# Graph network on one core: the flags of the source-ordered records made inside the update stage

**Profile.** How to read it: one execution, slowest core, us unless ns; L and a number is a source line. 1 busy time by engine, 2 the same in 40 slices (tenths; PEclk the granted TensorE clock), 3 DMA queues, 4 the chain that set the end, 5 groups by cost and what they waited for, 6 DMA issues and landing times. The chain is left out here.

```text
span 5363.9 us, 59937 instructions
## 1 busy us (share of the span) xinstructions
PE 3283.6 (61%) x11618; PEld 1803.2 (34%) x11618; DVE 3443.5 (64%) x11169; ACT 2319.2 (43%) x5207; POOL 2293.4 (43%) x1913
## 2 busy tenths in 40 slices
PE   4777888886466488483222533332332379999998
PEld 1223444444144244242112522222322333333333
DVE  6994555554476677686445644334545458888888
ACT  2334667665477345252542220001332345555554
POOL 3556556531566153351432527777888810000000
PEclk9997777776588699796555655555555589999999
DMA  2002333332233122122765943434333322222221
GB/s 105 0 0 70 98 100 99 99 99 77 61 85 89 41 54 54 36 62 52 178 159 116 239 92 85 77 75 85 77 82 78 76 76 79 79 79 79 76 78 64
DMA packets 662716, 443.44 MB, mean 83 GB/s; under 512 B 280178, under 2 KB 589407, under 8 KB 662115
## 3 DMA queue, kind: packets, MB, share of 16 engines
q1 hardware_dynamic: 388994, 274.17, 18.1%
q0 software_dynamic: 128000, 96.21, 9.5%
q10 hardware_dynamic: 145475, 70.43, 5.0%
HBM read 233.67 MB, written 210.61 MB: 83 GB/s over the span
## 5 line engine op out<-in xcount | busy, mean ns | idle before, releaser
L1950 PE MATMUL last_ps_z<-k_w,last_at 128*128 128x512 f32 x1568 | 749.9, 611 | 0.0
L2044 DVE SCALAR_TENSOR_TENSOR last_res<-last_zc,last_gate,last_res 128x128 f32<-128x128 f32 (+1 forms) x1960 | 558.6, 347 | 42.3 <-issue 1.8
L599 POOL DMA_INDIRECT gat_g<-gat_out,gat_rec x200 | 251.6, 1258 | 404.0 <-DMA gat_rec<-records_d 318.7
L1950 PEld LDWEIGHTS last_ps_z<-k_w,last_at 128*128 128x128 f32 x1568 | 276.4, 191 | 321.7 <-issue 321.7
L599 POOL DMA_INDIRECT gat_g<-in_x,gat_rec x200 | 259.1, 1296 | 285.1 <-DMA gat_rec<-records_d 188.0
L2005 ACT ACTIVATE last_zc<-last_ps_z 128x768 f32<-128x768 f32 x392 | 319.8, 816 | 65.1 <-PE last_ps_z L1950 45.7
L1213 POOL DMA_INDIRECT hop_g<-hop,hop_rec x200 | 251.4, 1257 | 90.4 <-issue 57.6
L1326 POOL DMA_INDIRECT node_rows<-gate_row,gate_rec x200 | 250.9, 1254 | 61.0 <-issue 60.4
L1338 POOL DMA_INDIRECT gate_g<-hops_sum,gate_rec x200 | 243.5, 1218 | 77.2 <-issue 60.0
L1530 POOL DMA_INDIRECT first_recinf<-node_info,first_recidx x200 | 242.4, 1212 | 76.8 <-issue 60.6
L1360 PE MATMUL gate_ps_m<-k_ident,gate_msg 125*128 125x125 f32 x100 | 27.4, 429 | 384.4 <-DVEq L1454 384.4
(11 more groups left out here) (335 smaller groups left out, 9169.9 us busy)
## 6 DMA issues: line engine op xcount, KB each, us to landing
node_rows<-first_row SPq DMA_DIRECT2D x97, 528.0 KB
last_row<-node_rows SPq DMA_DIRECT2D x97, 528.0 KB
first_x<-in_x SPq DMA_DIRECT2D x97, 256.0 KB
out<-last_res SPq DMA_DIRECT2D x97, 256.0 KB
gat_out<-gat_orow SPq DMA_DIRECT2D x75, 224.0 KB
hop<-hop_orow ACTq DMA_DIRECT2D x50, 224.0 KB
gat_rec<-records_d SPq DMA_DIRECT2D x75, 84.0 KB
rank_keyb_src<-in_src SPq DMA_DIRECT2D x1, 6250.0 KB, 18.2
```

The source lines that it names most:

```text
L599: nc.gpsimd.indirect_dma_start(g[w][:, k * T + t, :], None, src[:, :], bass.IndirectOffsetOnAxis(ap=rec[w][:].bitcast(I32)[:, t, word:word ...
L1950: return nc.tensor.matmul(ps_z[b][0:q, hs, :], at_[c % 2][:, t, 0:q], K.w3[:, hs, :], start=start, stop=not start)
L2044: nc.vector.scalar_tensor_tensor(out=res[w][0:q, t, :], in0=zc[c % 2][0:q, t, k, :], scalar=gate[c % 3][0:q, t, k:k + 1], in1=before, op0= ...
```

**Starting point.**

| what | value |
|---|---|
| time, median of 3 (lowest, highest) | 5365.11 us (5354.57, 5365.77) |
| profiled execution: own time, span | 5365.92 us, 5363.9 us |
| busy: TensorE, VectorE, ScalarE, GpSimd | 61%, 64%, 43%, 43% of the span |
| granted TensorE clock, mean | 0.739 |
| update stage's first load issue | 2896 us into the span |

**Reference program.**

```python
h = jnp.maximum(_layernorm(x, axis=-1), 0.0)
x = x + gcn(h, edge_index, weight, bias)          # second layer: norm * (x @ weight)[row], summed by col
h = jnp.maximum(_layernorm(x, axis=-1), 0.0)
# third layer: three hops, each a gather by col and a segment sum by row
emb = acc = h
for _ in range(3):
    emb = jax.ops.segment_sum(edge_val[:, None] * emb[edge_col], edge_row, num_segments=N)
    acc = acc + emb
x = x + acc / 4
```

**Patch.** The stage for the source-ordered flags is dropped, and its work is put into the loop of the update stage: two more loads per chunk, the diagonal block at the end of VectorE's step, the matmul at the head of TensorE's step and the copy behind ScalarE's first copy.

```diff
 def gcn_update(nc, K):
-    names = ["s_y", ..., "s_sth"]
-    with phase(nc, "upd", names, ["rec", "ld", "gat", "stx"]) as (block, s):
+    names = ["s_y", ..., "s_sth", "s_diag", "s_flag", "s_put"]
+    with phase(nc, "upd", names, ["rec", "ld", "gat", "stx", "recj"]) as (block, s):
...
+        recj = [s.sb(f"recj{u}", [P, T, 4]) for u in range(SLOTS)]
+        diag = s.sb("diag", [P, T, P], BF16)
+        ps_f = s.ps("f", [D, CH])
...
                         sp.wait_ge(s.stx[w], 2 * MOVED * turn(c, w))
                         hold(sp, s)
+                        sp.wait_ge(s.s_diag, c - SLOTS + 1)
+                        hold(sp, s)
+                    sp.dma_start(recj[w][0:LOW], rows_of(K.recj, at)[0:LOW]).then_inc(s.recj[w], 16)
+                    sp.dma_start(recj[w][LOW:P], rows_of(K.recj, at)[LOW:P]).then_inc(s.recj[w], 16)
                     sp.dma_start(rec[w][0:LOW], rows_of(K.recd, at)[0:LOW]).then_inc(s.rec[w], 16)
...
                 if c := stage(2):
                     c, w, at = c
+                    pe.wait_ge(s.s_diag, c + 1)
+                    pe.wait_ge(s.s_put, c)
+                    nc.tensor.matmul(ps_f[:], K.onesb[0:P, :], diag[:].rearrange("p t e -> p (t e)"),
+                                     start=True, stop=True).then_inc(s.s_flag, 1)
                     pe.wait_ge(s.s_y, c + 1)
...
                     nc.scalar.copy(yst[:], ps_s[:]).then_inc(s.s_ys, 1)
+                    act.wait_ge(s.s_flag, c + 1)
+                    nc.scalar.copy(K.nstartj[:, bass.ds(at, CH)], ps_f[:]).then_inc(s.s_put, 1)
...
                     nc.vector.drain().then_inc(s.s_y, 1)
+                    v.wait_ge(s.recj[w], turn(c, w) * MOVED + MOVED)
+                    v.wait_ge(s.s_flag, c)
+                    nc.vector.tensor_tensor(diag[:], K.identb[0:P, 0:P].unsqueeze(1).to_broadcast((P, T, P)),
+                                            recj[w][:, :, J_NSTART:J_NSTART + 1].to_broadcast((P, T, P)),
+                                            ALU.mult).then_inc(s.s_diag, 1)
...
+                K.nstartj = K.nlast
                 gcn_update(nc, K)
-                K.nstartj = K.nlast
-                flags(nc, K, "flags_j", K.recj, (J_NSTART,), (K.nstartj,), 4)
                 for n in range(3):
                     hop(nc, K, n)
```

More of the change, by code:

```diff
@@ L1028, in gcn_update @@
 def gcn_update(nc, K):
-    names = ["s_y", "s_xp", "s_ys", "s_yt", "s_mm", "s_x2", "s_sd", "s_sc", "s_h", "s_sth"]
-    with phase(nc, "upd", names, ["rec", "ld", "gat", "stx"]) as (block, s):
+    names = ["s_y", "s_xp", "s_ys", "s_yt", "s_mm", "s_x2", "s_sd", "s_sc", "s_h", "s_sth", "s_diag", "s_flag", "s_put"]
+    with phase(nc, "upd", names, ["rec", "ld", "gat", "stx", "recj"]) as (block, s):
         rec = [s.sb(f"rec{u}", [P, T, REC]) for u in range(SLOTS)]
```

**After the run.** The kernel now needs 0.89% less time.

| | before | after |
|---|---|---|
| time, median of 6 (lowest, highest) | 5365.44 us (5354.57, 5374.47) | 5316.40 us (5306.89, 5325.79) |
| ratio, with its 95% interval | 1 | 0.9911 (0.9895 to 0.9927) |
| profiled execution: own time, span | 5365.92, 5363.9 us | 5316.73, 5314.8 us |
| busy: TensorE, VectorE, ScalarE, GpSimd | 61, 64, 43, 43% | 61, 65, 44, 43% |
| granted TensorE clock, mean | 0.739 | 0.745 |

The account below looks back on a forecast made before the run. The prediction took the store of the normalised rows and VectorE's wait for TensorE to bound update steps, with the flags stage wholly on the path. 5365 - 48.7 + 17 = 5333 us, range 5315 to 5350 us.

Parts of the forecast that it names:

- the 48.7 us of the flags stage: Between update stage and first hop: all 48.7 us lie on the path and disappear with the stage.
- 2.5 us a chunk unhidden: Flag work moved into the update stage's 25 steps: about 2.5 us a chunk, or 62 us, if nothing were hidden.
- 0.7 us of that stay: Update stage: an estimated 0.7 us a chunk of the moved flag work stays, 17 us in all.
- two things bound a step of the update stage: ScalarE idle 3.79 and 5.55 us for the previous store; VectorE waits 1.36 us for TensorE's products.
- The step of 7.40 us: Update stage: 7.40 us from one step to the next; the flag copy fits into ScalarE's idle time there.
- the flag matmul delays the transposes and the copy delays the square root: Update stage: flag matmul precedes transposes, copy precedes the square root VectorE awaits; VectorE's added 0.68 us is only partly hidden.
- more small loads also delay the stores: Update stage: DMA engines show a share of 1.06, so more small loads also delay stores; no separate size.
- The rival: Update stage: hardly anything hides, loads crowd out the pacing store, 62 us return, about 5378 us; slower by over 0.2%: 0.04.

**Why the prediction was right in its direction and too careful in its size.**

- The claim: the 48.7 us of the flags stage lie on the path and disappear. Right, and this is the main cause of the outcome. With that stage simply left out the kernel took 5315.3 us, 50.5 us under the kernel before; the changed kernel took 5316.4 us. What is gone is a stage between two barriers, in which 25 chunks passed in turn through load, product, matmul and copy while each engine mostly waited: VectorE was busy 17.0 us and TensorE 14.6 us of it.

- The claim: the moved work would cost 2.5 us a chunk unhidden, and 0.7 us of that stay, 17 us in all. The direction was reasoned, the 0.7 us was a guess that no row gave, and it was mis-sized. The update stage took 253.1 us with the flag work and 246.1 and 250.5 us in two executions without it, so 3 to 7 us came back, 0.1 to 0.3 us a chunk; by the medians 1.1 us, which is not told from nothing. The measured 5316.4 us lies 16.6 us under the forecast, near the lower end of its range. Of the 49.1 us between the two traces 7.1 us arose in untouched code behind the update stage. That is chance: in the traces of the eight kernels that code took 2165.6 to 2172.7 us.

- The claim: two things bound a step of the update stage, the store of the normalised rows, for which ScalarE waits, and VectorE waiting for TensorE. The first was wrong. With five tiles for those rows the 66 us of waiting for the store were gone, and the stage still took 251.2 us, the kernel 5315.6 us. A long wait need not be what sets the pace. The second was small: in the kernel before VectorE waited for those products in 10 of the 25 steps, 10.5 us in all. The step of 7.40 us that was read was also a short one; twelve steps from 2935.14 to 3044.06 us average 9.1 us.

- The claim: the flag matmul delays the transposes and the copy delays the square root, so part of VectorE's 0.68 us shows. Hardly. With product, matmul and copy done twice in each step the stage took 258.5 us, 5.4 us more than with the work done once, against the 25 steps times 1.9 us = 47 us that the second dose would cost unhidden. VectorE was busy 151 us and ScalarE 71 us of the 253 us, and the second dose mostly fitted into the rest.

- The claim: more small loads also delay the stores. A load does cost something, but what the runs point to is SyncE's queue, which issues the loads. Before, 250 load issues and the short gaps between them filled 190 us of 214.6, and longer gaps, most of them waits, were 24.6 us. With the two added loads a step it was 208.5 of 223.2 us, with 14.7 us in longer gaps. The added issues took 23.6 us, but the ten others fell by 15.0 us. With the flag loads issued three times a step the longer gaps were down to 2.6 us and the kernel took 5341.1 us, 24.7 us more, though almost no bytes were added. With a quarter less traffic and the same number of issues the queue took 130.0 us and the stage fell to 228.4 us. So of the parts of the flag work the loads came closest to costing something, and there was enough wait in that queue to hold them.

- The Trainium skill, "DMA: Bandwidth & Descriptors", section "Issuing engines are not separate DMA queues", says that starting DMAs from several engines at once only saves the sequencer the time to initiate them, which it calls usually small beside the DMA itself. For a single DMA the trace of the kernel before agrees: a load issue took 0.67 us on average (166.6 us for 250), and a store of the normalised rows 5.5 to 8.9 us from its issue to the end of ScalarE's wait for it. But ten issues a step add up, here to 166.6 of the stage's 246.1 us. Whether issuing the flag loads from another engine would save anything was not tried.

- The rival: if hardly anything hides, the whole 62 us return. That would have needed a chain of engines without room; twice the flag computation shows that there was room for more than one dose.

What stays open: how much of the last few microseconds is the loads and how much the computation, since the same update stage differs by 4.4 us between two executions; and what sets the step. In the kernel before, SyncE's queue was nearly full and the DMA engines had a share of 0.99, and no run separates the two. Once the traffic is cut, the flag work costs 7.8 us of stage (228.4 against 220.6 us) and SyncE's queue has 36 to 50 us of longer gaps, so something else must share in the pace there; it was not looked for.

**What to carry to other kernels.**

A short stage of its own that runs each chunk through four engines in turn, between two barriers, can be worth nearly its whole length when a neighbouring stage has idle time on each of these engines; here it was. Price what moves by the queue that is fullest in the neighbour, and look at the queues that issue loads as well as at the engines: here the computation was nearly free, and it was the queue of load issues that had little room: 50 more issues fitted, and another 100 cost 24.7 us. Before you call a long wait the bound, take it away alone; here 66 us of it went and the time stayed.

**What the runs showed of the hardware.**

A load issue on SyncE's queue is not of constant length: at least 0.31 us, 0.67 us on average and 3.67 us at most in the kernel before. With a quarter less traffic in the changed kernel the average fell from 0.58 us (175.2 us for 300) to 0.43 us (130.0 us for 300), also for the loads whose own size stayed (104.5 to 81.2 us for 200). In the changed kernel 50 issues that fetch 8 KB a pair took 23.6 us of the queue, about 0.47 us each, as much as 50 that fetch a chunk of twelve times that size (the other records, 24.7 us) or of 250 KB (the source rows, 23.2 us). The other loads of 250 KB took 33.0 to 37.4 us for 50, so size alone does not tell.
